# Two attention layers rebuilt as one pipeline over heads, with float32r parts in 64-row tiles and the weighing ahead of the scores

## Chip, cores and metric

The kernel runs on all 8 cores of one Trainium2 chip, one image per core, and no core talks to another. The metric is the device time of the slowest core in microseconds (us).

## The reference, cut to what matters

```
# x: (8, 96, 32, 32); four pre-normed residual layers, x = x + layer(norm(x))
# layer 0: attention, 8 heads of dimension 12, over n = 1024 positions
qkv = einsum('bchw,oc->bohw', x, w_qkv) + b_qkv
attn = softmax(einsum('bhnd,bhmd->bhnm', q, k) * 12 ** -0.5)
out  = proj(einsum('bhnm,bhmd->bhnd', attn, v))
# layer 1: the same attention, q from x, but k and v from x sampled at
#          positions that a small convolution of q gives
# layer 2: RWKV mix; layer 3: depthwise convolutions
```

The sums are float32. All probabilities of one image and head are a 1024 x 1024 matrix.

## The kernel before

Programs of the five engines are written out by hand in blocks, with semaphores between them. A layer is a `group_norm` block, (in layer 1) a `sample` block, and an `attention` block; all engines meet at the end of a block. Names in the profile that begin with l_ are of the layer's own buffers.

`attention` needs exact scores from a fast matmul. Each of q and k (96 rows, 8 heads of 12) is split into three bf16 parts (`Parts`: first, second, third on ACT, their rests on DVE), the parts are written to DRAM (`parts`), and read back so that six products of parts, 72 rows, lie under one another for each head (`stack`, into `q_stack` and `k_stack`). Three more rows hold minus the maximum of each score row, so that the matmul gives score minus maximum, ready for the exponential. Rows 64 to 127 of the stacks are filled first by two large transfers.

A tile is 128 of one head's 1024 rows against all 1024 columns; 8 heads have 64 tiles. The work is done in this order.

1. The maxima of the first 40 tiles (`FIRST`), alone: PE makes both halves of a tile (L326), ACT copies one (L397), DVE scans both at once (L452).
2. Loop over 64 units (a unit is one head's 128 rows of k against 1024 columns of q): two score matmuls (L345) into one of two PSUM buffers `scores`, one exponential of 1024 columns on ACT (L404), and the weighing of an earlier unit by v (L294). Up to unit 26 the half tiles whose maxima still lack are made beside them (L280) and reduced by DVE (L465).
3. The output is turned, divided by its sum, turned back and projected (L477 to L501).

The order in the PE program of loop 2 is scores of unit u first, and then a quarter of the weighing of four units that are at least five units back:

```
pe.wait_ge(S["exp_done"], u - 1)      # before the scores of u: buffer free
...
late, quarter = divmod(u - 1, QUAD)
weigh(late - 1, quarter)              # weighs step late - 1; a step is 4 units
```

A weighing is four matmuls of 256 columns in float32, one in each group of 32 columns of the array; the profile shows each of them twice, 8 to a unit.

Of the kernel before, what the change touches and what calls it, by code (L numbers as in the profile page):

```python
# [12 lines left out]
BF16 = mybir.dt.bfloat16  # L13
ALU = mybir.AluOpType
# [12 lines left out]
HEADS, HEAD_DIM = 8, 12  # L27
QUAD = 4
QUADS = HEADS // QUAD
CHUNKS = N // P  # L30
STEPS = QUADS * CHUNKS
UNITS = STEPS * QUAD

Q_PART = (0, 0, 0, 1, 1, 2)
STACK = len(Q_PART) * HEAD_DIM
SHIFT_ROWS = 3
STACK_ALL = STACK + SHIFT_ROWS
TILES = HEADS * CHUNKS  # L40
FIRST = 40
# [93 lines left out]
def second_maxima():  # L135

    rest = HALVES * (TILES - FIRST)
    last = UNITS // QUADS - 6
    order = [[] for _ in range(UNITS)]
    for u in range(last):  # L140
        order[u] = list(range(rest * u // last, rest * (u + 1) // last))
    return order, last + 1


# [6 lines left out]
class Parts:  # L151
# [3 lines left out]
    def __init__(self, name, parts, rest, source, scale, sems, runs=tuple(half(h) for h in range(HALVES))):  # L155
        self.parts, self.rest, self.source, self.scale, self.runs = parts, rest, source, scale, runs
        self.product_done, self.rest_done, self.spilled = (sems(f"{name}_{n}") for n in ("product_done", "rest_done", "spilled"))
        self.part_done = [sems(f"{name}_part{i}_done") for i in range(3)]

    def first(self, act, h):  # L160
        act.wait_ge(self.product_done, h + 1)
        act.activation(self.parts[0][:, self.runs[h]], self.source(h), ACT.Copy, scale=self.scale).then_inc(self.part_done[0], 1)

    def rest_of_first(self, dve, h):
        dve.wait_ge(self.part_done[0], h + 1)
        dve.scalar_tensor_tensor(out=self.rest[:, self.runs[h]], in0=self.source(h), scalar=self.scale,
                                 in1=self.parts[0][:, self.runs[h]], op0=ALU.mult, op1=ALU.subtract).then_inc(self.rest_done, 1)

    def second(self, act, h):
        act.wait_ge(self.rest_done, h + 1)  # L170
        act.activation(self.parts[1][:, self.runs[h]], self.rest[:, self.runs[h]], ACT.Copy).then_inc(self.part_done[1], 1)

    def third(self, dve, h):
        dve.wait_ge(self.part_done[1], h + 1)
        dve.tensor_tensor(self.parts[2][:, self.runs[h]], self.rest[:, self.runs[h]], self.parts[1][:, self.runs[h]],
                          ALU.subtract).then_inc(self.part_done[2], 1)

    def spill(self, queue, to, first=0, count=HALVES, spilled=None):

        cols = slice(self.runs[first].start, self.runs[first + count - 1].stop)  # L180
        for i in range(3):
            queue.wait_ge(self.part_done[i], first + count)
            queue.dma_start(to[i].rearrange("d h n -> h d n")[:, :, cols], self.parts[i][:, cols]).then_inc(spilled or self.spilled, DMA_INC)


def stack(sp, t, quad, to, parts_dram, stacked):

    row = 0
    for part, count in ((0, 3), (1 - t, 2), (2 - 2 * t, 1)):

        at = parts_dram[t, part]
        sp.dma_start(to[row:row + count * HEAD_DIM, quad * QUAD:(quad + 1) * QUAD, :].rearrange("p h n -> p (h n)"),
                     bass.AP(tensor=at.tensor, offset=at.offset + quad * QUAD * N,
                             ap=[[C * N * t, count], [HEADS * N, HEAD_DIM], [1, QUAD * N]])).then_inc(stacked, DMA_INC)
        row += count * HEAD_DIM


PROBS_STEPS = 3

WARM_XHAT, WARM_SPILL, WARM_STACKS, WARM_SHIFT, WARM_PROJ = 3, 14, 10, 4, 4  # L200


def attention(nc, tag, bufs, x, mean, rstd, ident, warm, proj, proj_bias, parts_dram, sems, weights=None, q_scale=None,
              stacked=None, other=None):
# [3 lines left out]
    with ExitStack() as ctx:  # L208
# [8 lines left out]
        def do(place, engine):  # L217
# [3 lines left out]
        q_stack, k_stack, v_ext, xhat = bufs["q_stack"], bufs["k_stack"], bufs["v_ext"], bufs["xhat"]  # L221
        here = stacked is None
        probs = sb("probs", [P, PROBS_STEPS * QUAD, N])
        maxima = sb("maxima", [P, TILES - FIRST, HALVES])

        scanned = [sb(f"scanned{i}", [P, BANK - 1 + FIRST // 2]) for i in range(2)]
        half_scores = [sb(f"half_scores{i}", [P, BANK]) for i in range(3)]
        top = [sb(f"top{i}", [P, P]) for i in range(QUADS)]
        shift_rest = sb("shift_rest", [QUAD * CHUNKS, P])
        shift = [[sb(f"shift{quad}_{i}", [QUAD * CHUNKS, P], BF16) for i in range(SHIFT_ROWS)] for quad in range(QUADS)]  # L230
        out_heads = [sb(f"out_heads{i}", [P, N]) for i in range(QUADS)]
        out_turned = sb("out_turned", [P, N])
        inv = sb("inv", [P, N // 32])
        scores = [ps(f"scores{i}", [P, HALVES, BANK]) for i in range(2)]
        pv = ps("pv", [P, HALVES, BANK])
        aux = [ps(f"aux{i}", [P, BANK]) for i in range(2)]
        ring = [*scores, pv]

        S = {n: sems(f"{tag}_{n}") for n in (
            "xhat_ready", "v_done", "v_out", "ring_filled", "ring_copied", "ring_taken", "const_set",  # L240
            "scores_done", "exp_done", "pv_done", "top_done", "shift_done", "aux_filled", "aux_taken",
            "out_turned", "inv_done", "divided", "normed", "projected")}
        if here:
            stacked = [sems(f"{tag}_stacked{i}") for i in range(QUADS)]
            q, k = (Parts(f"{tag}_{name}", bufs["parts"][t], bufs["rest"][t], lambda h, t=t: scores[t][0:C, h, :], scale, sems)
                    for t, (name, scale) in enumerate((("q", q_scale), ("k", 1.0))))
        shift_in = [sems(f"{tag}_shift_in{i}") for i in range(QUADS)]
        block = ctx.enter_context(nc.Block())

        STACK_DMAS = 2 * 3 * DMA_INC  # L250
        beside, TURN_UNIT = second_maxima()
        REST = HALVES * (TILES - FIRST)

        SLOT_TURN, SLOT_REST, SLOTS = (0, REST + 1), 1, REST + 2

        def weighed(s):

            return s + 1 + (s + 1) // CHUNKS

        def slot(k):  # L260
            return aux[k % 2]

        @block.tensor
        def _(pe):
            def refill(k):

                if k >= 2:
                    pe.wait_ge(S["aux_taken"], k - 1)

            def turn(quad):  # L270
                pe.wait_ge(S["top_done"], quad + 1)
                refill(SLOT_TURN[quad])
                pe.transpose(slot(SLOT_TURN[quad])[:, 0:P], top[quad][:], ident).then_inc(S["aux_filled"], 1)

            def half_tile(m):

                t, i = divmod(m, HALVES)
                h, at = divmod(FIRST + t, CHUNKS)
                refill(SLOT_REST + m)
                pe.matmul(slot(SLOT_REST + m)[:], q_stack[:, h, at * P:(at + 1) * P],  # L280
                          k_stack[:, h, half(i)], start=True, stop=True).then_inc(S["aux_filled"], 1)

            def weigh(s, quarter):

                quad, c = divmod(s, CHUNKS)
                i, part = divmod(quarter, 2)
                if quarter == 0:
                    pe.wait_ge(S["exp_done"], (s + 1) * QUAD)
                if c == 0 and quad > 0 and part == 0:

                    pe.wait_ge(S["out_turned"], i + 1)
                cols = slice(part * BANK // 2, (part + 1) * BANK // 2)
                for g in range(QUAD):
                    ins = pe.matmul(pv[32 * g:32 * g + 32, i, cols], v_ext[:, c, quad * QUAD + g, :],  # L294
                                    probs[:, s % PROBS_STEPS * QUAD + g, quarter * BANK // 2:(quarter + 1) * BANK // 2],
                                    start=(c == 0 and part == 0), stop=(c == CHUNKS - 1), skip_group_check=True)
                if quarter == 3 or (c == CHUNKS - 1 and quarter == 1):
                    ins.then_inc(S["pv_done"], 1)


            if here:
                do("tensor", pe)
                keep_clock(pe, warm, pv[:, 0, :], WARM_XHAT)
                pe.wait_ge(S["xhat_ready"], 1)
                for t, made in enumerate((q, k)):
                    for i in range(HALVES):
                        pe.matmul(scores[t][0:C, i, :], weights[:, t * C:(t + 1) * C], xhat[:, half(i)],
                                  start=True, stop=True).then_inc(made.product_done, 1)
# [1344 lines left out]
```

## Time and profile before

| | us |
|---|---|
| time, median of 3 runs | 491.06 (490.82 to 491.22) |
| span of the profiled execution, slowest core (core 3) | 489.8 |
| spans of the 8 cores | 482.3 to 489.8 |
| PE busy | 377.0 (77%) |
| DVE busy | 309.1 (63%) |
| ACT busy | 241.4 (49%) |

The profiled execution has no time of its own beside its span. The median of the runs is 1.3 us above that span: 1.3 us lie around it. Busy shares are means over stages that have different limits; a PE busy figure is not PE at its peak.

### The profile page before, as it was taken

What the parts mean: (1) busy time and instruction counts of PE and PEld (TensorE: products, weight loads), DVE (VectorE), ACT (ScalarE), POOL (GpSimd) and SP (SyncE); (2) the same over time, 40 slices, a digit from 0 to 9 for tenths busy, and PEclk for the clock granted to TensorE, in tenths of its full rate; (3) what the DMA queues carried; (4) which work ended last, traced back from release to release, by engine and by line L of the source; (5) the groups of instructions that cost most, each with busy time, mean ns of one, the idle gap of its engine ahead of it and who ended that gap; (6) DMA issues with size and microseconds to landing.
All of it is one profiled execution on the core that took longest, in us unless ns stands there. A gap on an engine that the chain in (4) does not pass through costs nothing. (4 is left out here: it accounts for less than half of the span.)

```text
span 489.8 us, 6824 instructions; the slowest of 8 cores (482.3 to 489.8 us)
## 1 busy us (share of the span) xinstructions
PE 377.0 (77%) x2752; PEld 140.0 (29%) x2752; DVE 309.1 (63%) x448; ACT 241.4 (49%) x320; POOL 60.5 (12%) x53
## 2 busy tenths in 40 slices
PE   7733555799999989978556556999999898915894
PEld 2310111132222234345311112232222232304394
DVE  3501999987630064889209998887200459997794
ACT  1501555576799922331205544667999238307031
POOL 4500000000000000047100000000000027661000
PEclk9955999899999999999969997999999989965998
DMA  7972000000000001002250000000000049980001
GB/s 210 192 150 82 27 0 0 2 1 1 3 1 1 1 2 36 17 16 65 89 105 3 0 0 3 1 0 2 3 1 1 0 62 125 138 62 0 1 4 35
DMA packets 44383, 17.70 MB, mean 36 GB/s; under 512 B 38783, under 2 KB 42031, under 8 KB 43775
## 3 DMA queue, kind: packets, MB, share of 16 engines
q1 hardware_dynamic: 43583, 16.13, 19.8%
q10 hardware_dynamic: 624, 0.91, 0.7%
q8 instruction: 21, 0.34, 0.3%
q0 software_dynamic: 144, 0.22, 0.2%
q14 instruction: 11, 0.09, 0.1%
HBM read 11.58 MB, written 3.04 MB: 30 GB/s over the span
## 5 line engine op out<-in xcount | busy, mean ns | idle before, releaser
L404 ACT ACTIVATE l_probs<-l_scores 128x1024 f32<-128x1024 f32 x128 | 130.8, 1024 | 35.5 <-PE l_scores L345 29.4
L452 DVE TENSOR_TENSOR_SCAN l_scanned<-l_scores,l_half_scores 128x512 f32<-128x512 f32 x54 | 62.5, 1197 | 44.2 <-ACT l_half_scores L397 44.2
L294 PE MATMUL l_pv<-l_probs,v_ext_sb 128*32 128x256 f32 x1024 | 80.1, 390 | 0.2
L345 PE MATMUL l_scores<-q_stack_sb,k_stack_sb 128*128 128x512 bf16 x256 | 77.9, 386 | 3.1 <-DVE l_scanned L452 3.1
L465 DVE TENSOR_REDUCE l_maxima<-l_aux 128x1 f32<-128x512 f32 x96 | 63.6, 691 | 13.6 <-PE l_aux L280 13.6
L326 PE MATMUL l_scores<-k_stack_sb,q_stack_sb 128*128 128x512 bf16 x108 | 39.9, 430 | 37.3 <-DVE l_scanned L452 21.3
L397 ACT ACTIVATE l_half_scores<-l_scores 128x512 f32<-128x512 f32 x54 | 32.2, 597 | 66.0 <-PE l_scores L326 43.9
L477 DVE STREAM_TRANSPOSE l_out_turned<-l_pv 128x512 f32<-128x512 f32 x8 | 5.7, 706 | 73.8 <-PE l_pv L294 73.8
L280 PE MATMUL l_aux<-k_stack_sb,q_stack_sb 128*128 128x512 bf16 x96 | 37.4, 394 | 1.0 <-DVE l_maxima L465 0.8
L841 POOL TENSOR_TENSOR samp_six<-samp_weighed 128x576 f32<-128x576 f32 x8 | 11.8, 1476 | 198.2 <-DVE samp_weighed L817 198.2
L294 PEld LDWEIGHTS l_pv<-l_probs,v_ext_sb 128*32 128x32 f32 x1024 | 21.0, 108 | 52.0 <-issue 48.9
L452 DVE TENSOR_TENSOR_SCAN l_scanned<-l_pv,l_half_scores 128x512 f32<-128x512 f32 x26 | 31.1, 1196 | 0.0
L345 PEld LDWEIGHTS l_scores<-q_stack_sb,k_stack_sb 128*128 128x128 bf16 x256 | 18.5, 98 | 43.4 <-issue 33.5
L326 PE MATMUL l_pv<-k_stack_sb,q_stack_sb 128*128 128x512 bf16 x52 | 21.3, 426 | 12.3 <-DVE l_scanned L452 12.3
L326 PEld LDWEIGHTS l_scores<-k_stack_sb,q_stack_sb 128*128 128x128 bf16 x108 | 9.3, 104 | 66.5 <-DVE l_scanned L452 46.3
L148 PE MATMUL l_gn_unused<-warm_sb 128*128 128x512 bf16 x67 | 20.9, 471 | 6.1 <-PEq L1340 4.9
L397 ACT ACTIVATE l_half_scores<-l_pv 128x512 f32<-128x512 f32 x26 | 15.5, 597 | 16.0 <-DVE l_scanned L452 12.0
L676 PE MATMUL samp_samples<-img_sb,samp_wx 128*128 128x288 f32 x64 | 17.3, 415 | 2.8 <-DVE samp_weighed L817 2.6
L996 PE MATMUL l_region<-l_turn_mix,l_h 96*128 96x192 f32 x16 | 5.5, 535 | 16.5 <-DVE l_h L1142 16.5
L1538 POOL MEMSET l_xhat_sb<- 128x1156 f32 x1 | 1.1, 1061 | 138.4 <-POOLq L1340 138.4
L280 PEld LDWEIGHTS l_aux<-k_stack_sb,q_stack_sb 128*128 128x128 bf16 x96 | 9.3, 97 | 26.8 <-DVE l_maxima L465 19.1
L980 PE MATMUL l_region<-l_xhat_sb,w_conv_sb 128*96 128x512 f32 x36 | 15.6, 592 | 0.0
(237 smaller groups left out, 469.5 us busy)
## 6 DMA issues: line engine op xcount, KB each, us to landing
toeplitz_sb<-taps_rows SPq DMA_DIRECT2D x4, 1152.0 KB, 19.8
parts<-q_part_sb SPq DMA_DIRECT2D x6, 192.0 KB
q_stack_sb<-parts SPq DMA_DIRECT2D x4, 288.0 KB
k_stack_sb<-parts SPq DMA_DIRECT2D x4, 288.0 KB
q_stack_sb<-warm_sb SPq DMA_DIRECT2D x1, 1024.0 KB, 13.1
k_stack_sb<-bf_ones_sb SPq DMA_DIRECT2D x1, 1024.0 KB, 16.9
q_stack_sb<-parts SPq DMA_DIRECT2D x4, 192.0 KB
k_stack_sb<-parts SPq DMA_DIRECT2D x4, 192.0 KB
```

Of the source, the lines that this page charges most:

```text
L148: pe.matmul(bank, warm[:, 0:P], warm[:], start=True, stop=True)
L280: pe.matmul(slot(SLOT_REST + m)[:], q_stack[:, h, at * P:(at + 1) * P], k_stack[:, h, half(i)], start=True, stop=True).then_inc(S["aux_fil ...
L294: ins = pe.matmul(pv[32 * g:32 * g + 32, i, cols], v_ext[:, c, quad * QUAD + g, :], probs[:, s % PROBS_STEPS * QUAD + g, quarter * BANK // ...
L326: pe.matmul(ring[t % len(ring)][:, i, :], q_stack[:, h, c * P:(c + 1) * P], k_stack[:, h, half(i)], start=True, stop=True).then_inc(S["rin ...
L345: ins = pe.matmul(scores[u % 2][:, i, :], k_stack[:, quad * QUAD + g, c * P:(c + 1) * P], q_stack[:, quad * QUAD + g, half(i)], start=True ...
L397: act.activation(half_scores[t % len(half_scores)][:], ring[t % len(ring)][:, 0, :], ACT.Copy).then_inc(S["ring_copied"], 1)
L404: act.activation(probs[:, u % (PROBS_STEPS * QUAD), :], scores[u % 2][:].rearrange("p i n -> p (i n)"), ACT.Exp).then_inc(S["exp_done"], 1)
L452: dve.tensor_tensor_scan(scanned[t % 2][:, end - BANK + 1:end + 1], ring[t % len(ring)][:, 1, :], half_scores[t % len(half_scores)][:], fl ...
L465: dve.tensor_reduce(maxima[:, t, i:i + 1], slot(SLOT_REST + m)[:], AX.X, ALU.max).then_inc(S["aux_taken"], 1)
L676: ins = pe.matmul(samples[two][:, g, 0:WINDOW * GROUP_DIM].rearrange("p (r c) -> p r c", c=GROUP_DIM), wx[:, t * P:(t + 1) * P], img[:, tw ...
L841: pool.tensor_tensor(six[i][:], weighed[i][:, 0:WINDOW // 2], weighed[i][:, WINDOW // 2:], ALU.add).then_inc(S["six_done"], 1)
L980: ins = pe.matmul(ps_conv[0:C, i, :].rearrange("p (y x) -> p y x", x=W), weights["conv"][:, t, :], rows, start=(t == 0), stop=(t == 8))
```

## The change

`attention` is written anew, and its callers follow.

- q and k are split into two parts of type float32r (`Parts`: first on ACT, rest on DVE). Four products of parts, 48 rows, and two rows for the maximum stand in one half of the array's rows, two heads (a pair) in one stack. The stacks are made on the chip by matmuls with a matrix of copies (`build`) that ACT and DVE copy from PSUM. The transfers to DRAM and back and the filling of the stacks are gone. GpSimd sets up the copies and q/k weights in the first block.
- One loop of 77 steps takes the place of the two phases. Step k makes tile k (`tile_half`, two reductions on DVE) and, `LEAD` = 11 tiles later, unit k - 11 (`unit_half`), and weighs unit k - 12. No scans and half-score copies are left.
- A weighing is one head's unit: four matmuls of 256 columns, a quarter of the 1024 columns in each column group. The projection takes one head at a time, 12 rows in each of four row groups.
- In a step, the weighing is issued first, then the scores and the tile in turn.

```
+LEAD = CHUNKS + 3
+PROBS = 10
+RING = 3
+STEPS = UNITS + LEAD + 2
...
+def weighed_in_step(k):
+
+    v = k - LEAD - 1
+    if not 0 <= v < UNITS or v % CHUNKS == 0:
+        return []
+    return [v - 1, v] if v % CHUNKS == 1 else [v]
...
+            def build(t, pair, i):
+
+                rows = slice(32 * pair, 32 * pair + PAIR_DIM + 1)
+                for part in range(2):
+                    ins = pe.matmul(scores[t][:, i, :], copies[rows, t, part, :], bufs["parts"][t][part][rows, half(i)],
+                                    start=(part == 0), stop=(part == 1))
...
+                refill(r)
+                pe.matmul(ring[r % RING][:], head_rows(q_stack, h, PRODUCT_ROWS)[:, c * P:(c + 1) * P],
+                          head_rows(k_stack, h, PRODUCT_ROWS)[:, half(i)], start=True, stop=True).then_inc(S["ring_filled"], 1)
...
+                    else:
+                        pe.wait_ge(S["exp_done"], u - 1)
+                    if c == 0:
+                        pe.wait_ge(shift_in[h], SHIFT_ROWS * DMA_INC)
+                ins = pe.matmul(scores[u % 2][:, i, :], head_rows(k_stack, h, ALL_ROWS)[:, c * P:(c + 1) * P],
+                                head_rows(q_stack, h, ALL_ROWS)[:, half(i)], start=True, stop=True)
...
+            def weigh(u):
+
+                h, c = divmod(u, CHUNKS)
+                pe.wait_ge(S["exp_done"], u + 1)
+                if c == 0 and h > 0:
+                    pe.wait_ge(S["pv_turned"], h)
+                for j in range(QUARTERS):
+                    ins = pe.matmul(pv[32 * j:32 * j + 32, 0:QUARTER], v_ext[:, c, h, :],
+                                    probs[:, u % PROBS, j * QUARTER:(j + 1) * QUARTER],
+                                    start=(c == 0), stop=(c == CHUNKS - 1), skip_group_check=True)
...
+            for k in range(STEPS):
+                u = scores_of_step(k)
+                for v in weighed_in_step(k):
+                    weigh(v)
+                for i in range(HALVES):
+                    if u is not None:
+                        unit_half(u, i)
+                    if k < UNITS:
+                        tile_half(k, i)
+                if turn_of_step(k) is not None:
+                    turn(k, turn_of_step(k))
...
+            for h in range(HEADS):
+                pe.wait_ge(S["normed"], h + 1)
+                for j in range(QUARTERS):
+                    rows = slice(32 * j, 32 * j + HEAD_DIM)
+                    ins = pe.matmul(scores[j // 2][0:C, j % 2, 0:QUARTER], proj[rows, h % QUAD * QUADS + h // QUAD, :], out_heads[rows, h, :],
+                                    start=(h == 0), stop=(h == HEADS - 1), skip_group_check=True)
```

The first place is PE in the middle of layer 0's loop before, about unit 10, with the waits that each instruction carries. L280 is a half tile, L345 a unit's scores, L294 a weighing.

```order
L280 MATMUL l0_aux1<-k_stack_sb,q_stack_sb 128x512 [waits l0_aux_taken]
L294 MATMUL l0_pv<-l0_probs,v_ext_sb 32x256 x4
L280 MATMUL l0_aux0<-k_stack_sb,q_stack_sb 128x512 [waits l0_aux_taken]
L345 MATMUL l0_scores1<-q_stack_sb,k_stack_sb 128x512 [waits l0_exp_done]
L345 MATMUL l0_scores1<-q_stack_sb,k_stack_sb 128x512
L280 MATMUL l0_aux0<-k_stack_sb,q_stack_sb 128x512 [waits l0_aux_taken]
```

The same place in the changed kernel, two steps of its loop. L301 is a weighing, L289 a unit's scores, L268 a half tile.

```order
L301 MATMUL l0_pv<-l0_probs,v_ext_sb 32x256 [waits l0_exp_done]
L301 MATMUL l0_pv<-l0_probs,v_ext_sb 32x256 x3
L289 MATMUL l0_scores1<-q_stack_sb,k_stack_sb 128x512 [waits l0_exp_done]
L268 MATMUL l0_ring2<-k_stack_sb,q_stack_sb 128x512 [waits l0_ring_taken]
L289 MATMUL l0_scores1<-q_stack_sb,k_stack_sb 128x512
L268 MATMUL l0_ring0<-k_stack_sb,q_stack_sb 128x512 [waits l0_ring_taken]
L301 MATMUL l0_pv<-l0_probs,v_ext_sb 32x256 [waits l0_exp_done]
L301 MATMUL l0_pv<-l0_probs,v_ext_sb 32x256 x3
L289 MATMUL l0_scores0<-q_stack_sb,k_stack_sb 128x512 [waits l0_exp_done]
```

Before, only one weighing in four waits for exponentials, and for those of a step that ended several units ago. Now each weighing waits, for the exponential of the unit whose scores were issued in the step just before, and the next scores stand behind it.

The second place is SyncE ahead of layer 0's scores, before.

```order
L1404 DMA q_stack_sb<-warm_sb 64x16x512
L1404 DMA k_stack_sb<-bf_ones_sb 64x16x512
...
L183 DMA parts<-q_part0_sb 8x12x1024
...
L192 DMA q_stack_sb<-parts 36x1x4096
L192 DMA q_stack_sb<-parts 24x1x4096
L192 DMA q_stack_sb<-parts 12x4096
L192 DMA k_stack_sb<-parts 36x4096
```

And now, from the start of the attention block:

```order
L1368 DMA proj0_sb<-proj 12x4x192 x4
L1368 DMA proj1_sb<-proj 12x4x192 x4
L1373 DMA q1_scale_sb<-vectors 24x1 x4
L489 DMA q_stack_sb<-l0_shift0_0 1x8x128
L489 DMA q_stack_sb<-l0_shift0_1 1x8x128
```

All transfers that the first tile waited for are gone; what is left ahead of the maxima's rows (L489, two for each head) are late loads of weights.

## Rows read from the trace of the kernel before

**Rows 1.** Stages of layer 0: from:to, length, busy us (instructions) of each engine, clock, DMA.

```profile
45.20:92.50 47.30, 28.42 (x85) 6.13 (x85) 45.81 (x46) 23.78 (x40) 0.00 (x0) 0.91 0.03 13
172.40:179.70 7.30, 6.46 (x44) 2.47 (x44) 5.46 (x10) 0.00 (x0) 0.00 (x0) 1.00 0.01 3
```

**Rows 2.** Timeline, start of layer 0: start us, us, engine, instruction [idle before].

```profile
2.12 0.44 SPq L1396 DMA_DIRECT2D w_sb<-w  x1
...
2.75 1.12 POOL L1445 MEMSET v_ext_sb<- 128x1216 f32 x1
...
10.90 0.81 DVE L410 TENSOR_SCALAR xhat_sb<-x_sb,mean_sb,rstd_sb 96x1024 f32<-96x1024 f32 x1 [2.34 <-PEq L58]
...
12.28 3.87 PE L307 MATMUL l_scores<-xhat_sb,w_sb 128*96 128x512 f32 x8
...
45.21 1.89 PE L326 MATMUL l_scores<-k_stack_sb,q_stack_sb 128*128 128x512 bf16 x4 [13.02 <-DMA k_stack_sb<-parts]
```

**Rows 3.** Landing of the three loads into w0, w1 and w2 (tile w_sb).

```profile
DMA to landing us min/median/max: 5.3/6.2/8.4
```

**Rows 4.** Timeline of layer 0's loop, beside the half tiles.

```profile
92.51 0.60 PE L345 MATMUL l_scores<-q_stack_sb,k_stack_sb 128*128 128x512 bf16 x2 [1.04 <-DVE l_scanned L452]
...
93.16 2.85 ACT L404 ACTIVATE l_probs<-l_scores 128x1024 f32<-128x1024 f32 x3 [3.37 <-PE l_scores L345]
...
93.37 6.18 DVE L465 TENSOR_REDUCE l_maxima<-l_aux 128x1 f32<-128x512 f32 x10 [0.92 <-PE l_aux L280]
...
127.34 0.64 PE L294 MATMUL l_pv<-l_probs,v_ext_sb 128*32 128x256 f32 x8
...
127.92 0.39 PE L280 MATMUL l_aux<-k_stack_sb,q_stack_sb 128*128 128x512 bf16 x1
...
128.14 0.59 PE L345 MATMUL l_scores<-q_stack_sb,k_stack_sb 128*128 128x512 bf16 x2
...
128.88 0.64 PE L294 MATMUL l_pv<-l_probs,v_ext_sb 128*32 128x256 f32 x8
```

**Rows 5.** Timeline of layer 0's loop, its end.

```profile
163.62 8.77 ACT L404 ACTIVATE l_probs<-l_scores 128x1024 f32<-128x1024 f32 x8
...
170.16 0.64 PE L294 MATMUL l_pv<-l_probs,v_ext_sb 128*32 128x256 f32 x8
...
170.73 0.60 PE L345 MATMUL l_scores<-q_stack_sb,k_stack_sb 128*128 128x512 bf16 x2
...
171.26 3.12 PE L294 MATMUL l_pv<-l_probs,v_ext_sb 128*32 128x256 f32 x48
172.44 1.45 PEld L294 LDWEIGHTS l_pv<-l_probs,v_ext_sb 128*32 128x32 f32 x32 [0.59 <-ACT l_probs L404]
```

**Rows 6.** Timeline of layer 1: end of sampling, first tile, first and last exponential.

```profile
217.93 1.72 DVE L175 TENSOR_TENSOR q_part_sb<-q_rest_sb,q_part_sb 96x512 bf16<-96x512 f32 x1
...
235.00 0.27 ACT L162 ACTIVATE k_part_sb<-samp_samples 96x128 bf16<-96x128 f32 x1
...
254.96 1.72 PE L326 MATMUL l_scores<-k_stack_sb,q_stack_sb 128*128 128x512 bf16 x4 [2.90 <-DMA k_stack_sb<-parts]
...
302.73 1.94 ACT L404 ACTIVATE l_probs<-l_scores 128x1024 f32<-128x1024 f32 x2 [3.41 <-PE l_scores L345]
...
381.93 1.02 ACT L404 ACTIVATE l_probs<-l_scores 128x1024 f32<-128x1024 f32 x1
```

**Rows 7.** Groups by line, all layers: busy us, mean ns of one.

```profile
L345 PEld LDWEIGHTS l_scores<-q_stack_sb,k_stack_sb 128*128 128x128 bf16 x256 | 18.5, 98 | 43.4 <-issue 33.5 <-DVE l_scanned L452 4.5
L676 PEld LDWEIGHTS samp_samples<-img_sb,samp_wx 128*128 128x128 f32 x64 | 11.5, 189 | 8.8 <-issue 4.7 <-DVE q_rest_sb L166 1.0 <-ACT samp_wx L720 0.5
L980 PE MATMUL l_region<-l_xhat_sb,w_conv_sb 128*96 128x512 f32 x36 | 15.6, 592 | 0.0
L501 DVE SCALAR_TENSOR_TENSOR x_sb<-l_aux,vectors_sb,x_sb 96x512 f32<-96x512 f32 x4 | 3.0, 747 | 0.9 <-PE l_aux L366 0.9
```

**Rows 8.** Transfers of the maxima's rows: KB each, us to landing.

```profile
q_stack_sb<-l_shift SPq DMA_DIRECT2D x12, 8.0 KB, 1.8
```

More of the change, by code:

```diff
@@ L169, in second @@
[L169 to L183, printed above, removed]
@@ L198, with rest @@
[L198 to L204, printed above, removed]
+        act.activation(self.parts[0][:, self.runs[h]], self.source(h), ACT.Copy, scale=self.scale).then_inc(self.first_done, 1)
+    def rest(self, dve, h):
+        dve.wait_ge(self.first_done, h + 1)
+        dve.scalar_tensor_tensor(out=self.parts[1][:, self.runs[h]], in0=self.source(h), scalar=self.scale,
+                                 in1=self.parts[0][:, self.runs[h]].bitcast(F32), op0=ALU.mult,
+                                 op1=ALU.subtract).then_inc(self.rest_done, 1)
@@ L229, in attention @@
[L229 to L233, printed above, removed]
+        stacks, v_ext, xhat = bufs["stacks"], bufs["v_ext"], bufs["xhat"]
+        q_stack, k_stack = stacks
+        here = qk_weights is not None
+        probs = sb("probs", [P, PROBS, N])
@@ new lines, in attention, with outs, items_before @@
+        stack_out = [sems(f"{tag}_{n}_stack_out") for n in "qk"]
+        shift_in = [sems(f"{tag}_shift_in{i}") for i in range(HEADS)]
+        made = [Parts(f"{tag}_{name}", bufs["parts"][t], lambda h, t=t: scores[t][:, h, :], scale, sems)
+                for t, (name, scale) in enumerate((("q", q_scale), ("k", 1.0)))] if here else None
+        block = ctx.enter_context(nc.Block())
+        def outs(pair):
+            return HALVES + pair
+        def items_before(k):
+            return HALVES * k + sum(turn_of_step(i) is not None for i in range(k))
@@ L275, in half_tile @@
[L275 to L298, printed above, removed]
@@ L389, in _ @@
[L389 to L397 removed]
+                for i in range(HALVES):
+                    for t in range(2):
+                        made[t].first(act, i)
@@ L399, in _ @@
+            act.wait_ge(S["v_done"], 1)
+            for i in range(HALVES):
+                ins = act.activation(
+                    v_ext[:, i * CHUNKS_HALF:(i + 1) * CHUNKS_HALF, :, 0:HEAD_DIM],
+                    scores[0][:, i, :].rearrange("p (c n) -> p c n", n=P)[:, :, 0:C].rearrange("p c (h d) -> p c h d", d=HEAD_DIM),
+                    ACT.Copy)
+            ins.then_inc(S["v_out"], 1)
+            do("scalar before the exponentials", act)
             for u in range(UNITS):
-                s = u // QUAD
```

592 lines of the change are left out of this document (269 added, 323 removed).

## The prediction

> **What bounds the kernel now.** I read the spans first (482.3 to 489.8 us, so no core stands apart), then the windows of the stages, then the timeline. The two attention layers are what the change touches. Each has four stretches. *Set-up*: in layer 0 the normed x is made at 10.90, q and k leave PE about 16, but the first tile starts at 45.21 behind a wait for the k stack's transfer [rows 2]; in layer 1 the last part of k is taken at 235.00 and the first tile starts at 254.96 [rows 6]. *Maxima alone*: 47.3 us in which DVE is busy 45.81 and PE 28.42 [rows 1], so DVE sets it; the first exponential comes at 93.16 (layer 0) and 302.73 (layer 1) [rows 4, 6]. *Loop*: it ends with the last exponential, at 163.62 + 8.77 = 172.39 and at 381.93 + 1.02 = 382.95 [rows 5, 6]; that is 79.2 and 80.2 us for 64 units. Here PE sets the pace. A unit with no half tile beside it lasts 1.10 us (weighing to weighing, 170.16 to 171.26), one with two half tiles 1.54 (127.34 to 128.88) [rows 4, 5]. ACT needs less, 8.77 / 8 = 1.10 with its small gaps at most. *Tail*: 7.3 us [rows 1].
>
> What PE's unit is made of: from a weighing's start to the scores' start 0.57 (170.16 to 170.73), from the scores' start to the next weighing's 0.53 (170.73 to 171.26) [rows 5]. A half tile starts 0.22 before the scores (127.92 to 128.14) [rows 4], so a 512-column bf16 matmul holds PE for 0.21 and a pair for 0.43; 0.10 is the change from full-width scores to the column groups of the weighing. The weighings alone go at (3.12 - 0.4) / 48 x 8 = 0.45 a unit, near the 0.43 that two float32 passes of 256 columns at this pace take [rows 5]; so about 0.14 of the 0.57 is the change back.
>
> **What the change removes.** (a) *Transfers of the set-up, layer 0.* Afterwards the first tile follows the parts. q and k still come out of PE 1.38 + 3.87 us after the normed x starts [rows 2]; then the last first part on ACT (0.6), its rest on DVE (0.7), a build (two matmuls, 0.43) and hand-overs (0.3): 7.3 us. With the block entered at 10.90 that would be a first tile at 18.2. But GpSimd has new work in the first block, on whose end all engines wait: it copies w0, issued at 2.12 and landing 5.3 to 8.4 later [rows 2, 3], so at 7.4 to 10.5; behind that stand 12 small casts (estimate 0.1 to 0.2 each), and the fill of v_ext and the taps, 1.95 (the fill of v_ext alone is 1.12) [rows 2]. It ends between 10.9 and 15.2; I take 12, entry 12.3, 1.4 late. First tile 19.6: **-25.6**. The removed fills and projection weights shared the queue; I give nothing for that. (b) *Layer 1.* The last ACT part is at 235.00; DVE loses two third parts of q and one of k from its sampling work (one of 1.72 stands at 217.93) [rows 6]; of these I count 2.2 on the path. Then 0.27, 0.33 for the rest, 0.6 for the block's change, eight build matmuls of 0.21: 235.9, **-19.1**. Bounds for the 2.2: 0 and 4.5.
>
> (c) *Maxima alone.* Eleven steps of lead remain. A step reduces two half tiles; DVE does ten in 6.18, so 0.62 each [rows 4], and with builds between them on PE I take 1.28 a step: tile 9 starts 9 x 1.28 + 0.7 = 12.2 after the first (0.7: sixteen matmuls for v in step 6 that the ring of three banks does not cover). Its maxima are transposed 1.4 later, then 0.33 transposition, 0.75 queued reduction, 0.55 split, 1.85 transfer of the second row [rows 8], and 0.65 scores to exponential (92.51 to 93.16) [rows 4]: first exponential 17.8 after the first tile. Before it was 47.9 and 47.8. **-30.1 and -30.0.** Until now the change wins 25.6 + 30.1 + 19.1 + 30.0 = 104.8 us.
>
> **What it adds: a loop through ACT.** In the step of unit u PE first weighs unit u - 1, and that waits for the exponential of u - 1, whose scores were issued one step before; the scores of u stand behind it in PE's program. So the exponential of u cannot start until that of u - 1 has ended *and* a weighing and two score matmuls have been done. One turn is: exponential's end to weighing 0.05 (172.39 to 172.44) [rows 5]; weighing to scores 0.57 [rows 5]; first to second score matmul 0.21; second score matmul to exponential 0.65 - 0.21 = 0.44; the exponential 1.02 [rows 6]. Sum 2.29, against 1.10 to 1.54 before. The Trainium skill ("TensorE: Matmul & The Clock Gate", Part 3) has the rule that speaks against this order: PE's queue lets weight loads run ahead, but matmuls start and end in program order, so no score matmul slips past a waiting weighing. By that rule the trace agrees: at 172.44 the last weighings stood until ACT's last exponential ended. By the opposite (scores could pass) a unit would take the longer of ACT's 1.07 and PE's work, and the sum would be that of the last rival below.
>
> Where the half tile shares the row half of the unit it stands between the two score matmuls: +0.21, 2.50. The tile is 11 ahead, so by heads' parity 3 of 8 steps are such; in the other 5 the two lie in different halves of the array's rows. Whether these run side by side no row shows. The nearest is the weighing, whose four column groups do (eight passes of 0.21 in 0.45) [rows 5]; I take yes, bound no (+0.21 there too). The Trainium skill ("TensorEngine Tiling", Key Properties) says that different tiles load and multiply in parallel. The sum by it is the one I use; serial halves are a rival below.
>
> A head's first unit is not weighed in its own following step but in the one after, so one interval in eight is ACT's alone, 1.07. A head: 4 x 2.29 + 3 x 2.50 + 1.07 = 17.73. Eight heads 141.8; 63 intervals and one exponential, and no tiles in the last head: -2.29 + 1.02 - 0.63, 139.9. *Rate of float32r.* No row has it. Below: bf16's 0.21 for 512 columns; above: float32's two passes of 15.6 / 36 = 0.43 [rows 7]. The parts are rounded pieces of a value, as bf16's were, and there is a product of each pair of them, which a full float32 matmul would make needless; I take 0.21. *Its weight load.* A float32 load of 128 columns took 189 ns, a bf16 one 98 [rows 7]; if the first behind each weighing is bare, +0.09, if hidden, 0. Half: 56 x 0.045 = 2.5. Loop 142.4: **+63.2** in layer 0 and **+62.2** in layer 1. The rest is covered: reductions (2 x 0.62 a step) and the pieces of each head's output lie under a 2.29 turn; so do the two transfers of each head's maxima, which land 0.5 before their unit. If that cover fails, each head waits the difference.
>
> (d) *Tail.* The last weighing 0.65, projections of 8 heads at 0.43 if the four row groups run together, 0.3, two additions of 0.75 [rows 7]: 6.0 against 7.3, **-1.3** a layer.
>
> **Sum.** -104.8 + 125.4 - 2.6 = +18.0. The median is the profiled span plus 1.3, and nothing of these 1.3 changes: 491.06 + 18 = **509**, slower.
>
> **Rivals.** *Faster, by a shorter hand-over* (12%). There are 2 x 56 turns; the sign turns when one is 0.16 shorter than 2.34. If, after a stall, PE needs neither the 0.14 of changing back nor a bare load (0.045), a turn is 0.185 less: -20.7, 488. For it: both gaps were seen only in a dense stream; against: none ever lacks. *Row halves one after another* (13%): +0.21 in four of eight intervals, 27 in a layer, 5.7; projections 1.7 a head instead of 0.43, of which 10.2 shows: 2 x 15.9 = 32, time 541. For it: no row of the trace has two row groups. *float32r at half the rate* (8%): pairs, half tiles and latency grow; a turn +0.43 to 0.64, the lead step limited by PE: about +36 a layer, 581. At float32's full four passes (2%) some 800. *The pipeline works as a pipeline* (5%): if weighing does not hold back the scores, PE needs 0.57 + 0.54 + 0.1 to 1.54 a unit and DVE 2 x 0.62 and a head's output between, a loop of about 99 us: 43 less than forecast in each layer, about 423. Against it stands the wait in the code. Other errors, both signs, 3%.
>
> **How the numbers follow.** The forecast's own case has 57%: 509, 495 to 522, from the GpSimd end (-1.1 to +3.2), sampling (-2.3 to +2.2), bare loads (+-5 in all), and 0.05 on a turn (+-5.6). The range runs from the faster rival to serial halves with margin, 484 to 548, and leaves out about 15% at half rate and the full pipeline. Faster: 12 + 5 = 17%; slower: the rest but 3% within 0.2%, 1 us, about what a measurement of this kernel tells from no change.
>
> **What would show it.** In the changed profile: first tiles at about 19.6, and 19 us nearer to the end of k's parts in layer 1; first exponential 18 us behind; exponentials of 1.02 with idle gaps of about 1.2 on ACT, seven in eight, that end with the scores; PE idle before each weighing, released by ACT. PE would be busy some 60% of the loop, as in the maxima stage, where 28.42 of 47.3 went with clock 0.91 [rows 1]; if the granted clock stayed at 0.5 (1.2 GHz) in the loop, PE's 1.2 of a turn would double and all this be too low. Wrong would be: a weighing that starts before the newest exponential ends, a 512-column float32r spacing above 0.21, or half tiles of the other parity that delay the second score matmul.

## The result, and the profile after

The changed kernel took **671.69 us** (median of 4 runs, 671.14 to 672.32), the kernel before on the same chip 490.94 (490.62 to 491.22): a ratio of 1.3678, 95% interval 1.3651 to 1.3705. Forecast were 509 us and a range of 484 to 548. "Slower" came true, for a cost ten times as large.

The page of the changed kernel, its slowest core: the span, the three engines, the granted clock in 40 slices, and the five largest groups.

```profile
span 670.4 us, 7120 instructions; the slowest of 8 cores (666.2 to 670.4 us)
PE 529.4 (79%) x2876; PEld 240.3 (36%) x2882; DVE 324.9 (48%) x576; ACT 201.8 (30%) x235; POOL 62.8 (9%) x71
PEclk8755555555555555899655555555555555988699
...
L402 DVE TENSOR_REDUCE l_maxima<-l_ring 128x1 f32<-128x512 f32 x256 | 168.1, 683 | 207.2 <-PE l_ring L268 207.2
L384 ACT ACTIVATE l_probs<-l_scores 128x1024 f32<-128x1024 f32 x128 | 129.3, 1023 | 287.6 <-PE l_scores L289 287.6
L301 PE MATMUL l_pv<-l_probs,v_ext_sb 128*32 128x256 f32 x1024 | 135.1, 634 | 89.4 <-ACT l_probs L384 86.3
L289 PE MATMUL l_scores<-q_stack_sb,k_stack_sb 50*128 50x512 f32 x256 | 157.3, 698 | 4.0 <-DMA q_stack_sb<-l_shift 4.0
L268 PE MATMUL l_ring<-k_stack_sb,q_stack_sb 48*128 48x512 f32 x256 | 155.2, 684 | 1.4 <-DVE l_maxima L402 0.7
```

Read the clock line first. It stands at 5 (1.2 GHz) through nearly the whole lead (the steps before the first exponential), the loop and the tail of both attention layers, and higher, mostly at 8 or 9, only ahead of, between and behind them. The mean over the span is 0.603 to 0.609 on every core; it was above 0.9 before. ScalarE waits 287.6 us for scores, VectorE 207.2 for half tiles: both now wait for PE, and PE waits 86.3 for ScalarE. That last wait is the loop through the exponential; the clock lengthens PE's part of it. The windows (columns as in [rows 1]) of layer 0's lead, its loop and its tail:

```profile
24.00:55.00 31.00, 28.21 (x68) 15.80 (x69) 15.21 (x26) 8.74 (x11) 0.11 (x1) 0.54 0.00 1
56.00:256.00 200.00, 156.26 (x739) 60.90 (x738) 82.31 (x169) 63.26 (x64) 0.00 (x0) 0.50 0.01 2
256.00:265.00 9.00, 8.06 (x72) 4.80 (x72) 1.35 (x4) 0.88 (x1) 0.00 (x0) 0.50 0.00 0
```

PE was busy for 156 of 200 us, a larger share than in the maxima stage before [rows 1], and had half its clock. One turn of the loop, from the timeline (weight loads and VectorE left out), answers to [rows 4]:

```profile
99.82 1.02 ACT L384 ACTIVATE l_probs<-l_scores 128x1024 f32<-128x1024 f32 x1 [2.75 <-PE l_scores L289]
...
100.90 1.08 PE L301 MATMUL l_pv<-l_probs,v_ext_sb 128*32 128x256 f32 x8 [0.28 <-ACT l_probs L384]
...
101.91 0.79 PE L289 MATMUL l_scores<-q_stack_sb,k_stack_sb 50*128 50x512 f32 x1
...
102.93 0.62 PE L289 MATMUL l_scores<-q_stack_sb,k_stack_sb 50*128 50x512 f32 x1
...
103.59 1.02 ACT L384 ACTIVATE l_probs<-l_scores 128x1024 f32<-128x1024 f32 x1 [2.75 <-PE l_scores L289]
```

It has the forecast's steps in the forecast's order, at other sizes (us): weighing to scores 1.01 (0.57 forecast), first to second score matmul 1.02 (0.42 with a half tile between), second score matmul to exponential 0.66 (0.44), exponential's end to weighing 0.06. That is 3.77 for 2.50; turns whose half tile is in the other row half took 3.35 (59.74 to 63.09) for 2.29.

### The profile page after: what moved, and what is told of

The parts are those of the page before. It is cut to its first block and busy times, and to the rows that moved or that the text cites. A ratio compares the mean times of both kernels' runs of the same rounds, so it can differ in the third digit from the quotient of the medians.

```text
span 670.4 us, 7120 instructions; the slowest of 8 cores (666.2 to 670.4 us)
## 1 busy us (share of the span) xinstructions
PE 529.4 (79%) x2876; PEld 240.3 (36%) x2882; DVE 324.9 (48%) x576; ACT 201.8 (30%) x235; POOL 62.8 (9%) x71
## 5 line engine op out<-in xcount | busy, mean ns | idle before, releaser
L402 DVE TENSOR_REDUCE l_maxima<-l_ring 128x1 f32<-128x512 f32 x256 | 168.1, 683 | 207.2 <-PE l_ring L268 207.2
L384 ACT ACTIVATE l_probs<-l_scores 128x1024 f32<-128x1024 f32 x128 | 129.3, 1023 | 287.6 <-PE l_scores L289 287.6
L301 PE MATMUL l_pv<-l_probs,v_ext_sb 128*32 128x256 f32 x1024 | 135.1, 634 | 89.4 <-ACT l_probs L384 86.3
L289 PE MATMUL l_scores<-q_stack_sb,k_stack_sb 50*128 50x512 f32 x256 | 157.3, 698 | 4.0 <-DMA q_stack_sb<-l_shift 4.0
L268 PE MATMUL l_ring<-k_stack_sb,q_stack_sb 48*128 48x512 f32 x256 | 155.2, 684 | 1.4 <-DVE l_maxima L402 0.7
L289 PEld LDWEIGHTS l_scores<-q_stack_sb,k_stack_sb 50*128 50x128 f32 x256 | 70.6, 311 | 100.7 <-issue 94.1
L301 PEld LDWEIGHTS l_pv<-l_probs,v_ext_sb 128*32 128x32 f32 x1024 | 28.2, 142 | 169.2 <-ACT l_probs L384 168.5
L268 PEld LDWEIGHTS l_ring<-k_stack_sb,q_stack_sb 48*128 48x128 f32 x256 | 70.5, 309 | 21.8 <-issue 8.6
L919 PE MATMUL l_region<-l_turn_mix,l_h 96*128 96x192 f32 x16 | 5.5, 535 | 14.9 <-DVE l_h L1065 14.9
L1185 PE MATMUL l_psum<-rows_t_sb,toeplitz_sb 128*32 128x32 f32 x576 | 14.2, 255 | 2.9 <-issue 2.5
L248 PE MATMUL l_scores<-k_part_sb,copies_sb 25*128 25x512 f32 x32 | 14.9, 595 | 0.0
L248 PE MATMUL l_scores<-q_part_sb,copies_sb 25*128 25x512 f32 x32 | 14.1, 568 | 0.3 <-PEq L519 0.3
L352 PE MATMUL l_scores<-l_out_heads,proj_sb 12*96 12x256 f32 x128 | 14.3, 636 | 0.0
```

The costliest lines, as they stand in the source:

```text
L248: ins = pe.matmul(scores[t][:, i, :], copies[rows, t, part, :], bufs["parts"][t][part][rows, half(i)], start=(part == 0), stop=(part == 1))
L268: pe.matmul(ring[r % RING][:], head_rows(q_stack, h, PRODUCT_ROWS)[:, c * P:(c + 1) * P], head_rows(k_stack, h, PRODUCT_ROWS)[:, half(i)], ...
L289: ins = pe.matmul(scores[u % 2][:, i, :], head_rows(k_stack, h, ALL_ROWS)[:, c * P:(c + 1) * P], head_rows(q_stack, h, ALL_ROWS)[:, half(i ...
L301: ins = pe.matmul(pv[32 * j:32 * j + 32, 0:QUARTER], v_ext[:, c, h, :], probs[:, u % PROBS, j * QUARTER:(j + 1) * QUARTER], start=(c == 0) ...
L352: ins = pe.matmul(scores[j // 2][0:C, j % 2, 0:QUARTER], proj[rows, h % QUAD * QUADS + h // QUAD, :], out_heads[rows, h, :], start=(h == 0 ...
L384: act.activation(probs[:, u % PROBS, :], scores[u % 2][:].rearrange("p i n -> p (i n)"), ACT.Exp).then_inc(S["exp_done"], 1)
```

## The experiments

Three theories could explain the clock: that matmuls on 48 and 50 rows leave it at 1.2 GHz (*rows*), that PE's waits of the new order do (*waits*), or that float32r does (*type*). Beside it stood the price of the order at the full clock. The parts below are in the order of the runs.

**1. Weighing issued last.**

```diff
-                for v in weighed_in_step(k):
-                    weigh(v)
                 for i in range(HALVES):
                     ...
+                for v in weighed_in_step(k):
+                    weigh(v)
```

> The changed kernel with one edit: in each step the weighing is issued behind the scores and the tile. Theory rows (matmuls in half of the array's rows leave the clock at 1.2 GHz in both attention layers, whatever PE waits for): clock 0.50 in the loops as in the changed kernel, and only the wait goes; PE then sets the unit, about 2.1 us (other half of the rows) and 2.9 us (same half) against 3.35 and 3.77, so some 50 us less in each layer, about 570 us. Theory waits (the clock is low because PE stands waiting for each exponential): clock 1.00 in the loops, a unit about 1.5 us, some 430 us.

Measured: 541.33 us (a second execution took 541.77), beside 491.99 for the kernel before. Neither number. The clock changes inside one loop, here on the slowest core:

```profile
60.00:80.00 20.00, 18.50 (x148) 8.50 (x146) 17.29 (x35) 12.20 (x13) 0.00 (x0) 1.00 0.01 1
80.00:100.00 20.00, 17.29 (x138) 7.60 (x141) 16.48 (x34) 12.18 (x12) 0.00 (x0) 0.94 0.01 2
100.00:120.00 20.00, 20.00 (x101) 8.32 (x97) 12.24 (x24) 8.01 (x8) 0.00 (x0) 0.50 0.01 1
```

While it is 1.00 the order gives 12 exponentials in 20 us, and 8 at 0.50, with PE busy in all of the 20. So a dense PE does not keep the clock here. It doesn't fall at a fixed place either: with the same program the eight cores of this execution lasted 487.8 to 539.4 us at mean clocks of 0.814 to 0.698, and core 6 still had 1.00 from 80 to 160 us. So few rows don't fix the clock at 1.2 GHz by themselves. The order has a part in it, since with the weighing first the clock never rose in the loop.

**2. Filling matmuls on all 128 rows.** The change's order, with one bf16 matmul of the warming kind (the kernel has such matmuls already: 128 rows, 512 columns, all zeros, result unused) ahead of each lead half tile and four ahead of each weighing's wait.

```diff
+                for _ in range(1 if k < LEAD else 0):
+                    pe.matmul(ring[r % RING][:], warm[:, 0:P], warm[:], start=True, stop=True)
...
+                if u is not None and u >= 2:
+                    pe.wait_ge(S["exp_done"], u - 1)
+                    for n in range(4):
+                        pe.matmul(scores[u % 2][:, n % HALVES, :], warm[:, 0:P], warm[:], start=True, stop=True)
                 for v in weighed_in_step(k):
                     weigh(v)
```

> The changed kernel with its order, and full-row bf16 matmuls of 512 columns put in on zeros: one before each half tile of the lead, four before each weighing's wait, where PE stood idle. Both theories on the clock expect it near 1.00. Then a turn should be the 2.29 and 2.50 us of the prediction's sum (up to 2.4 and 2.6 with fills that outlast the wait), the time 500 to 530 us. If the clock stays at 0.50 neither theory holds, and the fills make it slower than 672 us.

Measured: 599.68 us (598.91 to 600.45), ratio 1.2188 (1.2144 to 1.2232), some 70 above the 500 to 530 expected. Its lead and its loop:

```profile
24.00:66.00 42.00, 41.16 (x83) 18.49 (x84) 15.47 (x25) 8.49 (x10) 1.37 (x4) 0.51 0.00 1
80.00:220.00 140.00, 134.46 (x895) 52.21 (x903) 75.64 (x159) 58.31 (x57) 0.00 (x0) 1.00 0.01 4
```

The loop has the full clock and is 155 us long, from first to last exponential, in place of 201; one fill beside each lead half tile wasn't enough, and the lead grew (44.7 us from first tile to first exponential, in place of 31.5). Fills close PE's gaps as well as use all rows, so this run doesn't part rows from waits.

**3. The type alone.** Same rows, same order, but the score and tile matmuls read the upper half of each word as bf16 (a different product; the count and the rows stay).

```diff
-            return stack[HEAD_ROWS * (h % 2):HEAD_ROWS * (h % 2) + rows, h // 2, :]
+            words = stack[HEAD_ROWS * (h % 2):HEAD_ROWS * (h % 2) + rows, h // 2, :].bitcast(BF16)
+            return words.rearrange("p (n two) -> p n two", two=2)[:, :, 1]
```

> The changed kernel, the score and tile matmuls reading only the upper 16 bits of each float32r word as bf16, every second half word (this leaves out the lower bits of the parts, so the scores are coarser); rows, order and waits as they are. Theory type (float32r matmuls are what leaves the clock low): clock 1.00, time 500 to 520 us. Theory rows: clock 0.50, time as of the changed kernel, 660 to 680 us.

Measured: 648.52 us (648.43 to 648.61), ratio 1.3181 (1.3143 to 1.3219), mean clock 0.609 to 0.616. The clock stays low without float32r in the score and tile matmuls, so the type isn't the cause.

**4. The rows alone, in the kernel before.** All score and tile matmuls contract rows 0 to 63 (the products are incomplete). The cut shows the scores; the two tile matmuls are changed in the same way.

```diff
-                    ins = pe.matmul(scores[u % 2][:, i, :], k_stack[:, quad * QUAD + g, c * P:(c + 1) * P],
-                                    q_stack[:, quad * QUAD + g, half(i)], start=True, stop=True)
+                    ins = pe.matmul(scores[u % 2][:, i, :], k_stack[0:64, quad * QUAD + g, c * P:(c + 1) * P],
+                                    q_stack[0:64, quad * QUAD + g, half(i)], start=True, stop=True)
```

> The kernel before, its score and tile matmuls restricted to rows 0 to 63 of the stacks (this leaves out the last product and the maxima's rows, so the exponentials are of unshifted scores); same type, order, waits and counts. Theory rows: clock 0.50 in the stretches of scores and loops, where the row of before has 0.91 to 1.00, and the loops about 1.6 to 2 times as long: 600 to 660 us. Theory type or theory waits: clock as before, time 491 us within 1%.

Measured: 615.64 us (615.15 to 616.14), ratio 1.2513 (1.2476 to 1.2549), mean clock 0.645 to 0.652. The same two windows of the kernel before and, below it, of this run:

```profile
60.00:80.00 20.00, 10.89 (x36) 2.10 (x36) 20.00 (x19) 10.75 (x18) 0.00 (x0) 1.00 0.00 0
100.00:160.00 60.00, 60.00 (x509) 16.38 (x507) 30.50 (x53) 47.91 (x47) 0.00 (x0) 1.00 0.01 2
```

```profile
60.00:80.00 20.00, 18.50 (x38) 2.30 (x36) 20.00 (x19) 10.69 (x19) 0.00 (x0) 0.50 0.00 0
100.00:160.00 60.00, 60.00 (x249) 13.34 (x248) 29.26 (x44) 23.55 (x23) 0.00 (x0) 0.50 0.00 1
```

This is the run that decides. In the maxima stage 36 and 38 matmuls are issued in 20 us at VectorE's pace, of one kind, bf16, with one order; with 128 rows PE is busy 10.89 of them at full clock, with 64 rows 18.50 at half. In the loop PE is busy for 60.00 of 60.00 us in both. Neither float32r nor the pipeline is there. Each matmul lasts longer at the low clock, so the longer busy time is also its result; the number of matmuls isn't. The Trainium skill ("TensorE: Matmul & The Clock Gate", Part 1) describes a clock set by how busy PE has been; these rows don't agree with busy time as the measure, since 60.00 of 60.00 stands beside 0.50, and the measurement decides.

**5 and 6. The change with whole rows, weighing last and weighing first.** The query stack gets one 128-row tile for each head, with zeros in the rows of the pair's other head; the key stack stays. Each of these float32r matmuls then contracts 128 rows, for the same columns. Only the query side is zero there; the key side of those rows holds the pair's other head. Run 5 has run 1's edit besides.

```diff
         def head_rows(stack, h, rows):
-            return stack[HEAD_ROWS * (h % 2):HEAD_ROWS * (h % 2) + rows, h // 2, :]
+            return stack[:, h if stack is q_stack else h // 2, :]
...
+                other_half = slice(HEAD_ROWS, P) if h % 2 == 0 else slice(0, HEAD_ROWS)
+                pool.memset(q_stack[other_half, h, :].bitcast(F32), 0.0).then_inc(zeroed, 1)
...
-PROBS = 10
+PROBS = 6
```

> The changed kernel with the products on all 128 rows and the weighing issued last: the query stack keeps one head in a 128-row tile, the other 64 rows zero, so each score and tile matmul contracts 128 rows, with one pass of float32r as in the change; GpSimd clears the zero halves, ScalarE evicts the two halves of each query block apart, and six buffers of probabilities stand in place of ten to make room. Theory (half of the rows leaves the clock at 1.2 GHz, whole rows give 2.4): granted clock about 0.9 on every core and 1.00 in the loops, no fill matmuls needed; a step is then set by VectorE's two row maxima (2 x 0.66 us and their gaps) or TensorE's 0.57 of weighing and four products of 0.21, about 1.45 us, so the loop takes about 95 us in a layer in place of 142 of the forecast, and the whole about 430 us (415 to 450). Rival (the float32r data or the waits of the new order hold the clock down, not the rows): 0.6 mean, 0.5 in the loops, 600 us or more, at best the 540 us of the version with the weighing last on half rows.

> The same whole-row version, with the change's own order (each step's weighing issued ahead of its products). It prices the order alone, by e5. Theory: clock about 0.9, and a turn of the loop runs from the exponential through the weighing to the next scores and the next exponential: 1.02 + 0.08 + 0.57 + 3 x 0.21 of products not side by side + about 0.2 to the exponential, 2.5 us in seven of eight steps and 1.3 in one: 19 us for a head, 151 for a layer, against about 95 with the weighing last, so 2 x 56 = 110 us more than e5, about 530 to 545 us. Rival (waits hold the clock at 1.2 GHz even on whole rows): mean clock near 0.6 in the loops and 620 us or more.

Measured: **485.31 us** (484.27 to 485.67) with the weighing last, ratio 0.9897 (0.9879 to 0.9914), clock 0.891 to 0.904; 584.71 (582.78 to 586.07) with the weighing first, ratio 1.1918 (1.1887 to 1.1949), clock 0.868 to 0.876. So whole rows bring most of the clock back in the loop, without a fill and in either order, and PE's waits by themselves don't hold it down: the weighing-first loop has 0.93, and 1.00 from 70 to 170 us.

```profile
55.00:213.00 158.00, 111.41 (x742) 52.17 (x741) 81.35 (x170) 64.74 (x64) 0.00 (x0) 0.93 0.01 3
```

The order costs 584.7 - 485.3 = 99.4 us; a loop is 158.1 us, first exponential to the last one's end, against 111.8. Some 9 of the 99 are the clock again, which even on whole rows falls near the end of the weighing-first loops, where no half tiles are left and PE waits more: in layer 0 five turns there last 3.35 us in place of 2.41.

```profile
190.00:213.00 23.00, 14.81 (x86) 5.27 (x82) 1.36 (x4) 9.04 (x9) 0.00 (x0) 0.72 0.00 1
```

```profile
202.94 1.02 ACT L401 ACTIVATE l_probs<-l_scores 128x1024 f32<-128x1024 f32 x1 [1.39 <-PE l_scores L296]
205.35 1.02 ACT L401 ACTIVATE l_probs<-l_scores 128x1024 f32<-128x1024 f32 x1 [1.39 <-PE l_scores L296]
208.70 1.02 ACT L401 ACTIVATE l_probs<-l_scores 128x1024 f32<-128x1024 f32 x1 [2.32 <-PE l_scores L296]
```

The ordinary turn, from the timeline of the weighing-first version:

```profile
121.21 1.02 ACT L401 ACTIVATE l_probs<-l_scores 128x1024 f32<-128x1024 f32 x1 [1.62 <-PE l_scores L296]
...
122.29 0.64 PE L308 MATMUL l_pv<-l_probs,v_ext_sb 128*32 128x256 f32 x8 [0.88 <-ACT l_probs L401]
...
122.86 0.50 PE L296 MATMUL l_scores<-q_stack_sb,k_stack_sb 128*128 128x512 f32 x1
...
123.19 0.39 PE L275 MATMUL l_ring<-k_stack_sb,q_stack_sb 128*128 128x512 f32 x1
...
123.42 0.39 PE L296 MATMUL l_scores<-q_stack_sb,k_stack_sb 128*128 128x512 f32 x1
...
123.86 1.02 ACT L401 ACTIVATE l_probs<-l_scores 128x1024 f32<-128x1024 f32 x1 [1.62 <-PE l_scores L296]
```

2.65 = 1.02 + 0.06 + 0.57 + 0.56 + 0.44: the forecast's turn of 2.50, with 0.56 in place of 0.42 between the two score matmuls. The time is 40 us above the upper end of the 530 to 545 expected: 0.15 on each of the turns and those slow ones are some 25 of it; the rest isn't taken apart here. With the weighing last a unit takes 1.70 (exponentials at 119.61, 121.32, 123.02), PE's own work with no wait in it: 0.57, 0.34 for the first score matmul, 0.23 for each of the next two, 0.32 from the last half tile back to the weighing. My 430 us for it was 55 too low. I had counted 1.45 a unit and left out two things that the profile shows. One is a lead still at 0.50. The other is 23.0 us for the transfers of the shift rows (the rows with the maxima), as the score group's idle time says:

```profile
L296 PE MATMUL l_scores<-q_stack_sb,k_stack_sb 128*128 128x512 f32 x256 | 111.2, 449 | 23.0 <-DMA q_stack_sb<-l_shift 23.0
```

**7. Three quarters of the rows in the kernel before.** As experiment 4, with rows 0 to 95 (`[0:96, ...]`).

> The kernel before, its score and tile matmuls on rows 0 to 95 in place of all 128 (rows left out: the products are not complete). The same edit to rows 0 to 63 took 616 us with a mean clock of 0.65. Theory (a matmul on half of the rows is what leaves the clock at 1.2 GHz): with three quarters of the rows, the clock is in between or as in the kernel before; if whole, 491 us and 0.93. Rival (any matmul on fewer than 128 rows does it): 616 us and 0.65 again.

Measured: 494.28 us (492.73 to 494.43), ratio 1.0068 (1.0043 to 1.0092), mean clock 0.835 to 0.861. In between, but not by an in-between clock. The two windows of experiment 4 once more:

```profile
60.00:80.00 20.00, 18.60 (x36) 2.34 (x36) 20.00 (x19) 10.75 (x18) 0.00 (x0) 0.50 0.00 0
100.00:160.00 60.00, 59.79 (x497) 16.48 (x495) 33.58 (x58) 47.24 (x47) 0.00 (x0) 1.00 0.01 2
```

On 96 rows the sparse matmuls of the maxima stage leave the clock at 0.50, as on 64, and the dense loop has 1.00, as on 128. So rows and how densely the matmuls follow each other both bear on it. The low clock stands where VectorE sets the pace and covers it (its 20.00 of 20.00 us), so the time barely moves.

**8 and 9. What the whole-row version still waited for.** Run 8 puts a head's scores one step later; run 9 does that, and builds the stacks of pairs 1 to 3 on 128 rows (in place of 25), with ten fills during the first wait for the shift and four buffers of probabilities.

```diff
-LEAD = CHUNKS + 3
+LEAD = CHUNKS + 4
```

```diff
+                        ins = pe.matmul(scores[t][:, i, :], bufs["pair_copies"][:, pair - 1, t, part, :], bufs["parts"][t][part][:, half(i)],
+                                        start=(part == 0), stop=(part == 1))
...
+                if u == 0:
+                    for _ in range(FILLS):
+                        pe.matmul(pv[:], warm[:, 0:P], warm[:], start=True, stop=True)
```

> The whole-row version with the weighing last, with each head's scores one step later behind its maxima (four steps in place of three). In that version TensorE waited 23 us in all for the shift rows' transfers, about 1.4 us at each of 16 heads. Theory: the extra step of 1.7 us covers that wait, at the cost of one more step of products alone in each layer: 485 - 23 + 2 x 1.7, about 466 us. Rival (the shift is late for another reason and only moves with its head): 485 or a little more.

> As the run with the later scores, and the stack building of head pairs 1 to 3 on 128 rows too (copy matrices with zeros in the other pairs' rows, set once by GpSimd), in place of 25 rows, with 10 filling matmuls on the weighing's bank while the first scores wait for their shift, and four buffers of probabilities in place of six. In the whole-row version the lead of a layer still ran at a granted clock of 0.50, six steps of 3.15 us, four of whose matmuls contract 25 rows. Theory (few rows, not the waiting, hold the clock there): the lead runs at or near 1.00, its steps take about 1.5 to 1.7 us, 8 to 10 us less in a layer, and 1.5 us more is saved in the first score units: about 466 - 20 = 446 us (440 to 455). Rival (the clock of the lead is set by what went before it, the set-up's waits): clock still 0.50 in the lead, and the time that of the other run.

Measured: 464.82 us (462.93 to 465.76), ratio 0.9475 (0.9439 to 0.9510), and **445.98 us** (444.91 to 446.95), ratio 0.9103 (0.9076 to 0.9129). Both came out as expected. In run 8 the wait for the shift is 2.4 us in place of 23.0:

```profile
L296 PE MATMUL l_scores<-q_stack_sb,k_stack_sb 128*128 128x512 f32 x256 | 110.5, 448 | 2.4 <-DMA q_stack_sb<-l_shift 2.4
```

In run 9 the lead's steps shrink. Its timeline, with the builds at L253 and the half tiles at L283:

```profile
26.25 1.91 PE L253 MATMUL l_scores<-k_part_sb,pair_copies_sb 128*128 128x512 f32 x4
27.95 0.66 PE L283 MATMUL l_ring<-k_stack_sb,q_stack_sb 128*128 128x512 f32 x2
28.45 1.09 PE L253 MATMUL l_scores<-q_part_sb,pair_copies_sb 128*128 128x512 f32 x4
29.38 0.62 PE L283 MATMUL l_ring<-k_stack_sb,q_stack_sb 128*128 128x512 f32 x2
29.84 1.07 PE L253 MATMUL l_scores<-k_part_sb,pair_copies_sb 128*128 128x512 f32 x4
```

Four builds go from 1.91 to 1.09 us once the clock rises at about 28, some 15 us before the first fill (42.99). In run 8, whose builds have 25 rows, the clock stays at 0.50 from 26 to 46 us. In the changed kernel, on 25 rows too, the same four stayed slow:

```profile
30.39 2.07 PE L248 MATMUL l_scores<-q_part_sb,copies_sb 25*128 25x512 f32 x4
...
32.38 1.22 PE L268 MATMUL l_ring<-k_stack_sb,q_stack_sb 48*128 48x512 f32 x2
```

This version beats both kernels, by 9% and by 34%.

## Why the prediction was wrong

**The step that failed is the clock.** The prediction took 2.4 GHz for the lead and the loop because PE would be about as busy there as in the maxima stage [rows 1]. It had named the opposite ("if the granted clock stayed at 0.5 ... all this be too low"), and gave it neither a price nor a chance. The row it leaned on came from matmuls on 128 rows; the change's are on 48, 50 and 25. Busy time alone doesn't decide (runs 1, 4), the type doesn't either (run 3), nor do the waits by themselves (run 6). The rows do, in run 4, and runs 5, 6 and 9 show the reverse; beside the rows it matters how densely the matmuls follow (run 7 on 96 rows, the last turns of run 6 on 128). With whole rows in the change's own order 87.0 us of the 180.8 lost come back (671.7 to 584.7); what is left to the kernel before, 93.8, is less than the 99.4 between runs 6 and 5, which differ in the order alone.

Of the 162.6 us between the forecast's span (489.8 + 18 = 507.8) and 670.4:

- *Loop*: 142.4 forecast, 201.4 measured in both layers (55.48 to 256.88 in layer 0): 118.0.
- *Lead*: 17.8 from first tile to first exponential forecast; 31.5 and 32.4 measured: 28.3. Its step was 3.15, not 1.28, since two half tiles and four build matmuls at 1.2 GHz take longer than VectorE's two reductions.
- *Tail*: 6.0 forecast, 9.7 measured (256.88 to the last addition's end at 266.58): 7.4. The 64 projection matmuls, on 12 rows each, take 7.16.
- *First tile of layer 0*: 24.01, not 19.6: 4.4. Of this 1.4 is the block's entry, at 13.7 rather than 12.3, inside my bounds of 10.9 to 15.2; the q and k matmuls then took 5.94, not 3.87.
- *Layer 1's set-up*: about 2.8.

Together 160.9; 1.7 is left over. Small slips in the forecast's own sums don't change this: layer 1's first tile comes to 235.7 by its terms (235.9 stands there), GpSimd's end to 10.6 to 14.9 (10.9 to 15.2), and the loop counts half tiles beside units 53 to 55, where the code has none left (0.6 us too much a layer).

**The loop through ScalarE was right in kind, and too cheap.** PE did stop before each weighing, no score matmul passed it, and the exponentials follow the sum of one chain. By the Trainium skill ("TensorE: Matmul & The Clock Gate", Part 3), matmuls start in program order; the trace agrees, with the score matmul at 101.91 behind a weighing that waited until 100.90 for ScalarE. Two terms were mis-sized at the full clock. Between two score matmuls with a half tile between them run 6 shows 0.56, not 0.42: the first load behind a weighing is bare and costs 0.11 where I allowed 0.045 on average, and float32r goes at 0.23 for 512 columns, not 0.21. By the forecast's terms for serial halves a layer's loop is 55 x 2.50 + 8 x 1.07 + 1.02, less 10 x 0.21 for the turns that have no half tile: 145.0, for 158.1 measured. The two terms make about 8 of these 13 us (45 turns of 2.65, ten of 2.41 where 2.29 was forecast), and the five turns at the low clock about 5. Even with the clock right 509 would have been low; run 6, whose builds still ran on 25 rows, took 585.

**Right:** float32r in one pass. Row halves side by side: in the other parity the score and the half tile start together (105.68 and 105.69 us). The transfers gone from the set-up: the first tile came at 24.0 instead of 45.2. The long float32 weight load, 0.19 at 2.4 GHz. **The rivals:** row halves one after another, half rate and four passes are refuted. The shorter hand-over is too, by run 6. The pipeline that works as one needs the weighing last: its 423 can be compared with run 5's 485 and run 9's 446.

What isn't settled: why the order has a part in the clock when the rows are few (in run 1 it rises at times, and differently on each core; in the changed kernel never), and how rows and density together set it; run 7 is one point. In runs 5, 6, 8 and 9 more than rows changed (zeros, split evictions, fewer buffers); that the clock follows the rows rests on runs 4 and 7, where nothing else in the program did.

## What to carry to other kernels

Before splitting a contraction into tiles of 64 rows or fewer, look at the granted clock of a stretch that already runs on so few: row tiles side by side can save time and still lose if the clock halves. Padding a short contraction to 128 rows costs no columns, but gives up the side by side. Here one operand was zero in the added rows; that matmuls of zeros alone on 128 rows help the clock too is shown by run 2. In a loop PE, ScalarE, PE, issue what waits for the newest result behind what doesn't: that one edit was worth 99 us here. Then look again for what had been hidden, since a transfer that cost 4.6 us in all under a 2.65 us turn cost 23.0 under one of 1.70.

## What the runs showed of the hardware

- With the score and tile matmuls on 64 rows PE stayed at 1.2 GHz through a stretch in which it was busy all of the time (60.00 of 60.00 us). On 96 rows it had 0.50 where 36 matmuls came in 20 us, and 1.00 in the dense loop; on 128 it had 1.00 in both (runs 4 and 7, kernel before).
- Few rows don't exclude the full clock: with 48 and 50 rows and the weighing last it was 1.00 in some stretches and 0.50 in others, at different times on different cores (run 1). Nor do 128 rows secure it: 0.72 over the last 23 us of run 6's loop.
- bf16 matmuls on 128 rows and float32r matmuls on 128 rows both reach 1.00: float32r needs 0.23 us for 512 columns there (bf16 0.21), and 0.43 at 1.2 GHz.
- Two float32r matmuls in different row halves start 0.01 us apart, and such a turn is 0.42 us shorter (3.35 for 3.77 at 1.2 GHz).
